# Rotary embedding with tokens on the partitions: queries and keys projected as rows, pairs read reversed, the sums transposed by TensorE

## The chip, the cores and the metric

One core of one Trainium2 chip runs one program. The metric is the device time of one execution in microseconds (us); lower is better. The engines are TensorE (PE, its weight loads PEld), VectorE (DVE), ScalarE (ACT), GpSimd (POOL) and the DMA queues issued from SyncE (SP), ACT and POOL.

## The reference

A transformer block on x of 16 sequences x 256 tokens x 128 channels, all in float32: layer norm, one attention head with rotary embedding over all 128 channels, residual, layer norm, a mixture of 8 experts of which each token takes 2, residual. What matters here is the rotation:

```
def rope_rotate(x):                       # x: [B, T, C]
    cos, sin = cos(freqs), sin(freqs)     # freqs: [T, C], each frequency repeated for two channels
    xp = x.reshape(x.shape[:-1] + (C // 2, 2))
    x_rot = stack((-xp[..., 1], xp[..., 0]), axis=-1).reshape(x.shape)
    return x * cos + x_rot * sin
Q = rope_rotate(x @ Wq + bq)
K = rope_rotate(x @ Wk + bk)
V = x @ Wv + bv
A = causal(Q @ K.T / sqrt(C));  out = softmax(A) @ V @ Wo + bo
```

## The kernel before, in words

The program has two large stages. The attention stage walks over the 16 sequences (256 tokens each, two tiles of 128) and, for each, also routes its tokens to the experts and scatters them to DRAM. The expert stage then runs 39 tiles of 256 rows. The change touches the attention stage alone.

The attention stage is a software pipeline written out by hand: each engine has its own `step(c)`, a fixed list of pieces of work for sequences c, c-1, c-2 and c-3, which it runs in that order; semaphores tie the engines together. `attention_steps` unrolls the first steps, runs a hardware loop of two steps a turn, and unrolls the last ones. An engine runs its instructions strictly in the order of its list, so a piece that waits holds up all that stands behind it.

The path of one sequence c: VectorE takes the statistics (L652, L662), GpSimd the power for the deviation (L1246), ScalarE normalizes (`normalize1`, L1060). TensorE transposes the normalized tokens (`transpose_xn`, L458), ScalarE copies them out of PSUM (`copy_xnT`, L1086), so that channels stand on the partitions. TensorE projects: `project` (L470) is called twice, for keys and for queries, each with two matmuls of 256 columns, one with the weights and one with a copy whose column pairs are swapped (`wqk` holds wq, swapped wq, wk, swapped wk). So the product comes out transposed, channels on the partitions, 256 tokens in the columns, and its rotated partner with it. VectorE adds the bias (a column, `bcol_sb`), multiplies by cosine or sine and writes `rope_a`, `rope_b` (`rope`, L713: four instructions of 256 columns a sequence), then adds the two into `qkT` (`add_rope`, L722). In the next step of TensorE `scores` (L497, masks L500) reads `qkT` straight.

Then, a step of each engine later: VectorE takes the row maxima (`row_max`, L728), ScalarE the exponentials (L1102), TensorE transposes the probabilities (L509), ScalarE copies them (`copy_probT`, L1111), TensorE multiplies by the values (`attend`, L518 to L520), VectorE adds the residual (L743). The values come from `values` (L485, L486): the weights Wv and Wo are folded at the start (`fold_weights`, `copy_folded`), and the folded bias is split into three bf16 rows (`split_crow`), which a matmul of ones adds.

The lists of TensorE and VectorE, in the order of a step c in the middle of the run:

```
PE:  transpose_prob(c-2), values(c-1), transpose_xn2(c-3), attend(c-2), transpose_xn(c), logits(c-3),
     scores(c-1), project K(c), positions(c-3), project Q(c)
DVE: row_sum_inverse(c-2), residual(c-2), ..., row_max(c-1), ..., slot_by_expert(c-3), rope K(c), rope Q(c),
     ..., add_rope(c), ln1_stats(c+3), seen_before_next(c-3)
ACT: exponentials(c-2), normalize2(c-3), copy_probT(c-2), normalize1(c), copy_x2T(c-3), copy_xnT(c),
     copy_v(c-1), rows_high(c-3), gap_exp(c-3)
```

`positions` (L550, L552) are two matmuls of 16 columns for the routing. PSUM has 8 banks; before, keys and queries have a bank each and the values half a bank.

## Time and profile before

| | us |
|---|---|
| median of 3 runs | 297.23 (297.01 to 299.11) |
| the profiled execution | 298.22 |
| its span, first to last instruction | 296.4 |
| attention stage, from the page's slices | about 0 to 136 |
| expert stage | about 150 to 272 |

The profiled execution takes 1.0 us more than the median; 1.8 us of it lie outside the span. Over the whole span VectorE is busy 77%, TensorE 72%, ScalarE 61%, GpSimd 59%. In the timeline an f32 matmul stands as two records, an f32 transpose as one. The busy time of neighbouring instructions on one engine overlaps a little, so a cost on an engine's own time is read from the start of one instruction to the start of the next.

### The profile page before, as it was taken

Reading aid. Unit: us, or ns where it says so; the run is one execution under the profiler, and the core shown is the slowest. Engines: PE = TensorE matmul, PEld = TensorE weight load, DVE = VectorE, ACT = ScalarE, POOL = GpSimd, SP = SyncE. Lnnn points to the kernel's source line nnn. Section 1 sums busy time; section 2 is a strip of 40 time slices with the busy share of each in tenths; the row PEclk is TensorE's granted clock in tenths of the full one; section 3 lists DMA queues with packets and bytes.
Section 4 is the critical chain, followed back from the end, with each engine's and each line's share of the span. In section 5 each row is a group of like instructions: output and inputs, shape, how many; then the busy total and the mean of one; then the engine's idle time right before and its main releaser. Section 6 shows DMA issues by size and latency. Waiting matters only on the chain.

```text
span 296.4 us, 7435 instructions
## 1 busy us (share of the span) xinstructions
PE 214.2 (72%) x1645; PEld 183.2 (62%) x1646; DVE 228.5 (77%) x978; ACT 179.5 (61%) x520; POOL 174.0 (59%) x169
## 2 busy tenths in 40 slices
PE   0778877888887789541069999999999999983000
PEld 0567766776766677430048898898989989872000
DVE  3348999999999999978819888787887878786052
ACT  3226766666666677648027888787878878873000
POOL 6001176677776777777100777777777777778400
PEclk9999999999999999855569999999999999999555
DMA  7999001111111111113643644543443433191198
GB/s 218 274 354 291 7 29 38 48 37 37 44 39 37 47 38 41 43 47 103 121 73 56 93 103 103 98 100 88 93 99 82 98 83 81 53 321 37 54 309 248
DMA packets 49909, 30.85 MB, mean 104 GB/s; under 512 B 35457, under 2 KB 43010, under 8 KB 49890
## 3 DMA queue, kind: packets, MB, share of 16 engines
q1 hardware_dynamic: 40688, 18.93, 26.2%
q0 software_dynamic: 4544, 9.48, 10.3%
q10 hardware_dynamic: 4658, 2.23, 2.5%
q8 instruction: 7, 0.11, 0.2%
q14 instruction: 12, 0.10, 0.2%
HBM read 11.90 MB, written 13.61 MB: 86 GB/s over the span
## 4 chain that ended last, share of the span: by engine, by line
PE 29%; DVE 28%; issue 16%; DMA 9%; ACT 8%; POOL 4%; SPq 2%; ACTq 1%; POOLq 1%; DVEq 1%
PE bank L607 5%; ACT hid L1191 5%; PE bank L609 5%; PE bank L608 5%; DVE rope_a L713 3%; PE bank L622 3%; DVE st L652 3%; PE bank L624 3%; PE bank L623 3%; DVE rope_b L713 3%; POOL ybuf L1290 2%; DMA wf<-ybuf 2%; DVE nmax L728 2%; DMA ybuf<-ys,dest 2%; DVE x_sb L743 2%
## 5 line engine op out<-in xcount | busy, mean ns | idle before, releaser
L1290 POOL DMA_INDIRECT ybuf<-ys,dest x78 | 87.7, 1124 | 48.4 <-ACT ys L1212 26.4
L1191 ACT ACTIVATE hid<-bank,b1c 128x256 f32<-128x256 f32 x156 | 61.2, 475 | 31.3 <-PE bank L609 23.0
L1259 POOL DMA_INDIRECT slots<-rows,slot x64 | 64.3, 1004 | 25.0 <-issue 20.1
L607 PE MATMUL bank<-xtT,whl 128*128 128x256 f16 x156 | 43.4, 278 | 16.4 <-DMA xtT<-slots 13.5
L1025 DVE SCALAR_TENSOR_TENSOR hhl<-hid,hhl 128x1024 f16<-128x1024 f32 x39 | 47.8, 1226 | 1.3
L622 PE MATMUL bank<-hhl,whl 128*128 128x256 f16 x156 | 42.5, 273 | 1.9 <-ACT yT L1201 1.4
L609 PE MATMUL bank<-xtT,whl 128*128 128x256 f16 x156 | 43.3, 277 | 0.0
L608 PE MATMUL bank<-xtT,whl 128*128 128x256 f16 x156 | 43.3, 277 | 0.0
L1023 DVE TENSOR_SCALAR hhl<-hid 128x1024 f16<-128x1024 f32 x39 | 27.8, 712 | 19.7 <-ACT hid L1191 19.7
L623 PE MATMUL bank<-hhl,whl 128*128 128x256 f16 x156 | 42.5, 273 | 0.0
L624 PE MATMUL bank<-hhl,whl 128*128 128x256 f16 x156 | 42.5, 273 | 0.0
L470 PE MATMUL bank<-xnT,wqk_sb 128*128 128x256 f32 x128 | 36.5, 414 | 0.0
L1246 POOL TENSOR_TENSOR rstd<-ve,mhalf 128x4 f32<-128x4 f32 (+1 forms) x19 | 18.0, 949 | 30.3 <-DVE ve L693 30.1
L1060 ACT ACTIVATE xn<-x_sb,shift,rstd 128x128 f32 (+1 forms) x64 | 28.1, 487 | 5.6 <-DVE shift L701 5.1
L607 PEld LDWEIGHTS bank<-xtT,whl 128*128 x156 | 15.5, 99 | 20.0 <-issue 18.2
L1212 ACT ACTIVATE ys<-bank,wgt 128x128 f32<-128x128 f32 x78 | 25.4, 396 | 2.3 <-DMA ybuf<-ys,dest 2.3
L470 PEld LDWEIGHTS bank<-xnT,wqk_sb 128*128 128x128 f32 x128 | 23.5, 202 | 4.4 <-issue 0.5
L1102 ACT ACTIVATE prob<-bank,nmax 128x128 f32<-128x128 f32 (+1 forms) x32 | 13.2, 416 | 14.6 <-DVE nmax L728 14.6
L1201 ACT ACTIVATE yT<-bank,b2c 128x256 f32<-128x256 f32 x39 | 19.2, 491 | 1.9 <-PE bank L624 1.8
L713 DVE SCALAR_TENSOR_TENSOR rope_a<-bank,bcol_sb,cf_sb 128x256 f32<-128x256 f32 x32 | 15.2, 475 | 4.2 <-PE bank L470 4.2
L622 PEld LDWEIGHTS bank<-hhl,whl 128*128 x156 | 15.2, 98 | 4.5 <-issue 2.7
L652 DVE BATCH_NORM_STATS2 st<-x_sb 128x6 f32<-128x128 f32 (+1 forms) x64 | 15.4, 282 | 3.4 <-DMA x_sb<-x 3.1
(135 smaller groups left out, 489.0 us busy)
## 6 DMA issues: line engine op xcount, KB each, us to landing
wf<-w SPq DMA_DIRECT2D x1, 2048.0 KB, 9.5
wf<-ybuf SPq DMA_DIRECT2D x4, 512.0 KB, 6.1
wf<-ybuf SPq DMA_DIRECT2D x8, 256.0 KB, 5.9
out<-x_sb ACTq DMA_DIRECT2D x8, 256.0 KB, 4.2
ybuf<-ys,dest POOLq DMA_INDIRECT x78
slots<-padt SPq DMA_DIRECT2D x8, 133.0 KB, 4.2
slots<-rows,slot POOLq DMA_INDIRECT x64
slots<-padt SPq DMA_DIRECT2D x1, 931.0 KB, 6.1
```

What stands on the lines that cost most here:

```text
L470: mm = nc.tensor.matmul(ps[:, n * SEQ:(n + 1) * SEQ], wqk_sb[:, (first + n) * C:(first + n + 1) * C], xnT[:, par, :], start=True, stop=True)
L607: nc.tensor.matmul(ps_h[c % 2][k], hi, xh, start=True, stop=False)
L608: nc.tensor.matmul(ps_h[c % 2][k], hi, xl, start=False, stop=False)
L609: mm = nc.tensor.matmul(ps_h[c % 2][k], lo, xh, start=False, stop=True)
L622: nc.tensor.matmul(ps_yT, hi, hh, start=(k == 0), stop=False)
L623: nc.tensor.matmul(ps_yT, hi, hl, start=False, stop=False)
L624: mm = nc.tensor.matmul(ps_yT, lo, hh, start=False, stop=(k == HC - 1))
L713: op = nc.vector.scalar_tensor_tensor(out=dst[:, par, n * SEQ:(n + 1) * SEQ], in0=(ps_q, ps_k)[n][:, m * SEQ:(m + 1) * SEQ], scalar=bcol_s ...
L1025: nc.vector.scalar_tensor_tensor(out=hhl[:, c % 3, 1], in0=hid[:, c % 2], scalar=HS, in1=hi, op0=ALU.mult, op1=ALU.subtract).then_inc(hlo_ ...
L1191: op = nc.scalar.activation(hid[:, c % 2, k, :], ps_h[c % 2][k], ACT.Gelu, bias=b1c[:, bass.ds(e, 1), k], scale=1.0 / (XS * WS))
L1259: nc.gpsimd.indirect_dma_start(slots, bass.IndirectOffsetOnAxis(slot[:, par, a, k:k + 1], 0), rows[:, par, a, :], None).then_inc(scat[par] ...
L1290: nc.gpsimd.indirect_dma_start(ybuf, bass.IndirectOffsetOnAxis(dest[:, c % EU, a:a + 1], 0), ys[:, c % 3, a, :], None).then_inc(st_y[c % E ...
```

## The change

Queries and keys are projected the other way round: the transposed tokens are now the stationary operand and the weights `wqkv_sb` (wq and wk side by side, no swapped copies, then the folded value weights) the moving one. The result has tokens on the partitions and 256 columns (query and key channels) for each of the two token tiles. The bias is added as the values' bias was: a matmul of ones with the split rows, now 384 wide (`brow_b`). VectorE multiplies all 512 columns by the cosine in one instruction, and, reading each pair of channels in reverse, by the sine in another; the add writes `qk`. In the next step TensorE transposes `qk` in four pieces and ScalarE copies the 512 columns out into `qkT`. `values` is merged into `project`; the projection now stands ahead of `scores`; the folding of the weights and the split of the bias rows are moved ahead of the first projection, which waits for them and for the bf16 constants.

```diff
-        ps_q = bank[1][:, :]
-        ps_k = bank[2][:, :]
-        ps_v = bank[3][:, 0:SEQ].rearrange("p (a c) -> p a c", a=NT)
+        ps_qk = bank[1][:, :].rearrange("p (a c) -> p a c", a=NT)
+        ps_qk_swapped = ps_qk.rearrange("p a (c two) -> p a c two", two=2)[:, :, :, ::-1]
+        ps_v = bank[2][:, 0:SEQ].rearrange("p (a c) -> p a c", a=NT)
+        ps_qkT = bank[3][:, :]
...
-            sp.dma_start(wqk_sb[:], wqk).then_inc(ld_wqk, 16)
-            sp.dma_start(bcol_sb[:], bcol).then_inc(ld_wqk, 16)
+            sp.dma_start(wqkv_sb[:, 0:2 * C], wqk).then_inc(ld_wqk, 16)
...
-            def project(i, c, ps, first, done, read):
+            def project(i, c):
                 q, par = AU * i + c, c % 2
                 if isinstance(i, int) and c == 0:
-                    pe.wait_ge(ld_wqk, 32)
+                    pe.wait_ge(ld_wqk, 16)
+                    pe.wait_ge(ld_cb, 16)
+                    pe.wait_ge(wvo_ok, 2)
+                    pe.wait_ge(brow_ok, 8)
                 pe.wait_ge(xnT_ok, q + 1)
+                for ps, read, lo, hi, done in ((ps_qk, rope_ok, 0, 2 * C, qk_mm), (ps_v, v_ok, 2 * C, 3 * C, v_mm)):
+                    if not isinstance(i, int) or c >= 1:
+                        pe.wait_ge(read, q)
+                    for a in range(NT):
+                        nc.tensor.matmul(ps[:, a, :], ones_b, brow_b[:, lo:hi], start=True, stop=False)
+                        mm = nc.tensor.matmul(ps[:, a, :], xnT[:, par, a * P:(a + 1) * P], wqkv_sb[:, lo:hi],
+                                              start=False, stop=True)
+                    mm.then_inc(done, 1)
+            def transpose_qk(i, c):
+                q, par = AU * i + c, c % 2
+                pe.wait_ge(qk_ok, q + 1)
                 if not isinstance(i, int) or c >= 1:
-                    pe.wait_ge(read, q)
+                    pe.wait_ge(qkT_ok, q)
                 for n in range(2):
-                    mm = nc.tensor.matmul(ps[:, n * SEQ:(n + 1) * SEQ], wqk_sb[:, (first + n) * C:(first + n + 1) * C],
-                                          xnT[:, par, :], start=True, stop=True)
-                mm.then_inc(done, 1)
+                    for a in range(NT):
+                        at = (NT * n + a) * P
+                        mm = nc.tensor.transpose(ps_qkT[:, at:at + P], qk[:, par, a, n, :], ident)
+                mm.then_inc(qkT_mm, 1)
...
             def scores(i, c):
-                pe.wait_ge(qk_ok, q + 1)
+                pe.wait_ge(qkT_ok, q + 1)
...
             def step(i, c):
                 if has(i, c - 2, B):
                     transpose_prob(i, c - 2)
-                if has(i, c - 1, B):
-                    values(i, c - 1)
...
+                if isinstance(i, int) and c == 0:
+                    fold_weights()
                 if has(i, c, B):
                     transpose_xn(i, c)
-                if isinstance(i, int) and c == 0:
-                    fold_weights()
                 if has(i, c - 3, B):
                     logits(i, c - 3)
                 if has(i, c - 1, B):
+                    transpose_qk(i, c - 1)
+                if has(i, c, B):
+                    project(i, c)
+                if has(i, c - 1, B):
                     scores(i, c - 1)
-                if has(i, c, B):
-                    project(i, c, ps_k, 2, k_mm, rope_k_ok)
                 if has(i, c - 3, B):
                     positions(i, c - 3)
-                if has(i, c, B):
-                    project(i, c, ps_q, 0, q_mm, rope_q_ok)
...
-            def rope(i, c, n):
+            def rope(i, c):
-                dve.wait_ge((q_mm, k_mm)[n], q + 1)
-                for m, dst in enumerate((rope_a, rope_b)):
-                    op = nc.vector.scalar_tensor_tensor(
-                        out=dst[:, par, n * SEQ:(n + 1) * SEQ], in0=(ps_q, ps_k)[n][:, m * SEQ:(m + 1) * SEQ],
-                        scalar=bcol_sb[:, 2 * n + m:2 * n + m + 1], in1=cos_sin[n][m],
-                        op0=ALU.add, op1=ALU.mult)
-                op.then_inc((rope_q_ok, rope_k_ok)[n], 1)
+                dve.wait_ge(qk_mm, q + 1)
+                nc.vector.tensor_tensor(rope_a[:, par, :].rearrange("p (a c) -> p a c", a=NT), ps_qk, cos_t, ALU.mult)
+                nc.vector.tensor_tensor(rope_b[:, par, :].rearrange("p (a c two) -> p a c two", a=NT, two=2),
+                                        ps_qk_swapped, sin_pairs, ALU.mult).then_inc(rope_ok, 1)
...
+            def copy_qkT(i, c):
+                act.wait_ge(qkT_mm, q + 1)
+                if not isinstance(i, int) or c >= 2:
+                    act.wait_ge(s_mm, q - 1)
+                nc.scalar.copy(qkT[:, par, :], ps_qkT).then_inc(qkT_ok, 1)
```

The next two pieces are TensorE's, in a middle step, from the transposes of the normalized tokens on (L458). Before, the scores of the last sequence (L497, masks L500) follow the logits (L539) at once, and the projections (L470) stand behind them, around the two matmuls of `positions` (L550, L552):

```order
L458 MATMUL bank<-cf_sb,xn 128x128 x2
L539 MATMUL bank<-wr_sb,x2T 128x8 x2
L497 MATMUL bank<-qkT 128x128
L500 MATMUL bank<-cb_sb 128x128
L497 MATMUL bank<-qkT 128x256
L500 MATMUL bank<-cb_sb 128x128
L470 MATMUL bank<-xnT,wqk_sb 128x256 x2
L550 MATMUL bank<-chosen,cb_sb 128x16
L552 MATMUL bank<-seen,cb_sb 128x16
L470 MATMUL bank<-xnT,wqk_sb 128x256 x2
```

Now four transposes of `qk` (L488) and the whole projection with its bias rows and the values (L474, L475) stand between the logits (L538) and the scores (L497):

```order
L458 MATMUL bank<-cf_sb,xn 128x128 x2
L538 MATMUL bank<-wr_sb,x2T 128x8 x2
L488 MATMUL bank<-cf_sb,qk 128x128 x4
L474 MATMUL bank<-brow_b,cb_sb 128x256
L475 MATMUL bank<-wqkv_sb,xnT 128x256
L474 MATMUL bank<-brow_b,cb_sb 128x256
L475 MATMUL bank<-wqkv_sb,xnT 128x256
L474 MATMUL bank<-brow_b,cb_sb 128x128
L475 MATMUL bank<-wqkv_sb,xnT 128x128
L474 MATMUL bank<-brow_b,cb_sb 128x128
L475 MATMUL bank<-wqkv_sb,xnT 128x128
L497 MATMUL bank<-qkT 128x128
```

Nothing of the old work that stood behind the scores is left there but `positions`.

ScalarE in one of the last full steps, from the copy of the second norm's transposes (`x2T`) to the exponentials of the next step (`prob`), before:

```order
L1118 COPY x2T<-bank 128x256
L1086 COPY xnT<-bank 128x256
L1093 COPY v_sb<-bank 128x256
L1126 CAST rows<-xn 128x2x128
L1133 ACTIVATE eg<-gap 128x2
L1102 ACTIVATE prob,rsum<-bank,nmax 128x128
```

and now:

```order
L1122 COPY x2T<-bank 128x256
L1083 COPY xnT<-bank 128x256
L1097 COPY qkT<-bank 128x512
L1130 CAST rows<-xn 128x2x128
L1137 ACTIVATE eg<-gap 128x2
L1090 COPY v_sb<-bank 128x256
L1106 ACTIVATE prob,rsum<-bank,nmax 128x128
```

The copy of `qkT` is new and the copy of the values has moved behind the gap's exponential (`eg`).

## Rows read from the trace of the kernel before

**Rows 1.** Busy by stretch, one step: length, PE, PEld, DVE, ACT, POOL, clock, DMA
```profile
61.67:68.55 6.88, 5.61 (x39) 4.80 (x39) 6.67 (x44) 4.49 (x14) 4.96 (x5) 1.00 0.12 40
```

**Rows 2.** Timeline of VectorE, one step: start, length, line, operation, tiles, count, idle before
```profile
68.55 0.62 DVE L728 TENSOR_REDUCE nmax<-bank 128x1 f32<-128x128 f32 x2
...
70.05 0.47 DVE L713 SCALAR_TENSOR_TENSOR rope_a<-bank,bcol_sb,cf_sb 128x256 f32<-128x256 f32 x1
...
71.62 0.15 DVE L848 TENSOR_TENSOR rows<-wfirst,eg 128x2 f32<-128x2 f32 x1
...
72.09 0.68 DVE L722 TENSOR_TENSOR qkT<-rope_a,rope_b 128x512 f32<-128x512 f32 x1
72.69 0.48 DVE L652 BATCH_NORM_STATS2 st<-x_sb 128x6 f32 x2
...
75.47 0.62 DVE L728 TENSOR_REDUCE nmax<-bank 128x1 f32<-128x128 f32 x2
```

**Rows 3.** Timeline of ScalarE, the same step
```profile
69.33 0.37 ACT L1102 ACTIVATE prob<-bank,nmax 128x128 f32<-128x128 f32 x1 [0.98 <-DVE nmax L728]
...
70.31 0.88 ACT L1060 ACTIVATE xn<-x_sb,shift,rstd 128x128 f32 x2
71.10 0.46 ACT L1111 COPY probT<-bank 128x384 f32<-128x384 f32 x1
71.46 0.88 ACT L1060 ACTIVATE xn<-x_sb,shift,rstd 128x128 f32 x2
```

**Rows 4.** Timeline of TensorE, the same step
```profile
69.38 0.17 PE L550 MATMUL bank<-chosen,cb_sb 128*128 128x16 bf16 x1 [1.27 <-DVE seen L816]
...
69.51 1.10 PE L470 MATMUL bank<-xnT,wqk_sb 128*128 128x256 f32 x4
70.44 0.49 PE L509 MATMUL bank<-cf_sb,prob 128*128 128x128 f32 x3
70.77 0.22 PE L485 MATMUL bank<-crow_b,cb_sb 128*128 128x128 bf16 x1
...
71.44 0.40 PE L530 MATMUL bank<-cf_sb,xn 128*128 128x128 f32 x2
71.67 0.42 PE L518 MATMUL bank<-v_sb,probT 128*128 128x128 f32 x2
...
72.39 0.44 PE L458 MATMUL bank<-cf_sb,xn 128*128 128x128 f32 x2
72.67 0.59 PE L539 MATMUL bank<-wr_sb,x2T 128*128 128x8 f32 x4
73.11 0.47 PE L497 MATMUL bank<-qkT 128*128 128x128 f32 x2
...
73.96 0.22 PE L500 MATMUL bank<-cb_sb 128*128 128x128 bf16 x1
```

**Rows 5.** Timeline: row maxima of the first, the second and the last sequence
```profile
20.17 0.62 DVE L728 TENSOR_REDUCE nmax<-bank 128x1 f32<-128x128 f32 x2 [3.46 <-PE bank L500]
...
26.36 0.61 DVE L728 TENSOR_REDUCE nmax<-bank 128x1 f32<-128x128 f32 x2
...
121.81 0.61 DVE L728 TENSOR_REDUCE nmax<-bank 128x1 f32<-128x128 f32 x2
```

**Rows 6.** Timeline of the start: the constants' DMA issue, the first projection
```profile
4.81 6.11 SPq L382 DMA_DIRECT2D cb_sb<-cb  x1
...
9.26 3.78 PE L470 MATMUL bank<-xnT,wqk_sb 128*128 128x256 f32 x8
```

**Rows 7.** DMA issues: size, median us from issue to landing
```profile
cb_sb<-cb SPq DMA_DIRECT2D x1, 128.0 KB, 10.0
```

**Rows 8.** Busy by stretch behind the last scores, columns as in rows 1
```profile
121.00:122.00 1.00, 0.00 (x0) 0.00 (x0) 1.00 (x12) 1.00 (x4) 0.80 (x1) 1.00 0.20 68
122.00:123.00 1.00, 0.19 (x2) 0.13 (x2) 1.00 (x8) 1.00 (x6) 0.91 (x2) 1.00 0.20 68
123.00:124.00 1.00, 0.48 (x2) 0.48 (x3) 1.00 (x11) 0.47 (x3) 0.90 (x1) 0.56 0.00 0
```

More of the change, by code:

```diff
@@ L43 @@
 XS, WS, HS = 64.0, 64.0, 16.0
-CF_COS_Q, CF_SIN_Q, CF_COS_K, CF_SIN_K = 0, SEQ, 2 * SEQ, 3 * SEQ
+CF_COS, CF_SIN = 0, 2 * SEQ
 CF_ID = 4 * SEQ
@@ L61, with block_kernel @@
 EXPERT_TURNS = (TILES - 1 - EXPERT_HEAD) // EXPERT_UNROLL
-def block_kernel(nc, x, wqk, wvT, wo, bcol, bv, bo, wr, w1, b1, w2, b2, cf, cb, out):
+def block_kernel(nc, x, wqk, wvT, wo, bqk, bv, bo, wr, w1, b1, w2, b2, cf, cb, out):
     ctx = ExitStack()
@@ L200, in block_kernel @@
         ident = cf_sb[:, CF_ID:CF_ID + P]
-        cos_sin = [(cf_sb[:, CF_COS_Q:CF_COS_Q + SEQ], cf_sb[:, CF_SIN_Q:CF_SIN_Q + SEQ]),
-                   (cf_sb[:, CF_COS_K:CF_COS_K + SEQ], cf_sb[:, CF_SIN_K:CF_SIN_K + SEQ])]
+        cos_t, sin_t = (cf_sb[:, at:at + 2 * SEQ].rearrange("p (a c) -> p a c", a=NT) for at in (CF_COS, CF_SIN))
+        sin_pairs = sin_t.rearrange("p a (c two) -> p a c two", two=2)
         ident_b = cb_sb[:, CB_ID:CB_ID + P]
@@ L472, in project @@
-                mm.then_inc(done, 1)
-            def values(i, c):
-                q, par = AU * i + c, c % 2
-                pe.wait_ge(xnT_ok, q + 1)
-                if isinstance(i, int) and c == 0:
-                    pe.wait_ge(wvo_ok, 2)
-                    pe.wait_ge(ld_cb, 16)
-                    pe.wait_ge(crow_ok, 8)
-                if not isinstance(i, int) or c >= 1:
-                    pe.wait_ge(v_ok, q)
-                for a in range(NT):
-                    nc.tensor.matmul(ps_v[:, a, :], ones_b, crow_b[:], start=True, stop=False)
-                    mm = nc.tensor.matmul(ps_v[:, a, :], xnT[:, par, a * P:(a + 1) * P], wvo[:], start=False, stop=True)
-                mm.then_inc(v_mm, 1)
+                    for a in range(NT):
+                        at = (NT * n + a) * P
+                        mm = nc.tensor.transpose(ps_qkT[:, at:at + P], qk[:, par, a, n, :], ident)
@@ L555, in fold_weights @@
             def fold_weights():
-                pe.wait_ge(ld_wv, 48)
+                pe.wait_ge(ld_wv, 64)
                 pe.wait_ge(bvb_ok, 2)
                 nc.tensor.matmul(ps_wvo, wvT_sb[:], wo_sb[:], start=True, stop=True)
-                nc.tensor.matmul(ps_crow, bvb[:], wo_sb[:], start=True, stop=False)
-                nc.tensor.matmul(ps_crow, onesf[:], bo_sb[:], start=False, stop=True).then_inc(wvo_mm, 1)
+                nc.tensor.matmul(ps_brow[:, 0:2 * C], onesf[:], bqk_sb[:], start=True, stop=True)
+                nc.tensor.matmul(ps_brow[:, 2 * C:3 * C], bvb[:], wo_sb[:], start=True, stop=False)
+                nc.tensor.matmul(ps_brow[:, 2 * C:3 * C], onesf[:], bo_sb[:], start=False, stop=True).then_inc(wvo_mm, 1)
             def step(i, c):
@@ L922, in step @@
             def step(i, c):
+                if isinstance(i, int) and c == 0:
+                    split_brow()
                 last = isinstance(i, int) and c - 2 == B - 1
@@ L1137, in copy_folded @@
                 act.wait_ge(wvo_mm, 1)
-                nc.scalar.copy(wvo[:], ps_wvo).then_inc(wvo_ok, 1)
-                nc.scalar.copy(crow[:], ps_crow).then_inc(wvo_ok, 1)
+                nc.scalar.copy(brow[:], ps_brow).then_inc(wvo_ok, 1)
+                nc.scalar.copy(wqkv_sb[:, 2 * C:3 * C], ps_wvo).then_inc(wvo_ok, 1)
             def weights_high(n):
@@ L1163, in step @@
                     copy_x2T(i, c - 3)
+                if isinstance(i, int) and c == 0:
+                    copy_folded()
                 if has(i, c, B):
                     copy_xnT(i, c)
-                if isinstance(i, int) and c == 0:
-                    copy_folded()
                 if has(i, c - 1, B):
-                    copy_v(i, c - 1)
+                    copy_qkT(i, c - 1)
                 if has(i, c - 3, B):
@@ L1176, in step @@
                     gap_exp(i, c - 3)
+                if has(i, c, B):
+                    copy_v(i, c)
             attention_steps(act, step, 0, 3)
@@ L1307, in constants @@
     cf = np.zeros((P, CF_N), np.float32)
-    for at, t in ((CF_COS_Q, cos * scale), (CF_SIN_Q, sin * scale), (CF_COS_K, cos), (CF_SIN_K, sin)):
-        cf[:, at:at + SEQ] = t
+    for at, t in ((CF_COS, cos), (CF_SIN, sin)):
+        t = t.T.reshape(NT, P, 1, C).transpose(1, 0, 2, 3)
+        cf[:, at:at + 2 * SEQ] = np.concatenate([t * scale, t], axis=2).reshape(P, 2 * SEQ)
     cf[:, CF_ID:CF_ID + P] = np.eye(P)
```

75 lines of the change are left out of this document (35 added, 40 removed).

## The prediction

> **What bounds the kernel now.** I first read the busy time of one attention step, cut from one row maximum to the next. VectorE works 6.67 of the 6.88 us, TensorE 5.61, ScalarE 4.49, and the granted clock is 1.00, the upper level of 2.4 GHz [rows 1]. So the step is VectorE's list, end to end.
>
> Then I read the three engines' timelines of a neighbouring step for the loop that goes through all of them, because a pipeline in fixed order has a second limit: the way from the row maximum of one sequence to that of the next. It starts at 68.55 [rows 2]. ScalarE's exponentials start at 69.33, the second normalization at 70.31, the copy of the transposed probabilities at 71.10 [rows 3]; TensorE multiplies by the values at 71.67, transposes the next tokens at 72.39, makes the logits at 72.67 and starts the next scores at 73.11, whose last mask matmul begins at 73.96 and lasts 0.22 [rows 4]. So the scores are there at 74.18, while VectorE comes to that row maximum at 75.47 [rows 2]. The loop is 74.18 - 68.55 = 5.63 us long, the list 6.92: the loop has 1.29 us to spare, and that is the margin to which I hold the change.
>
> **The change part by part.**
>
> VectorE. Removed: four products of 256 columns, from 70.05 to 71.62, 1.57 us, so 0.39 each [rows 2]. Added: two of 512 columns out of PSUM; no such row exists. The add of 512 columns out of SBUF takes 0.60 (72.09 to 72.69) [rows 2], two of the old products 0.78; so one costs 0.60 to 0.78. I take 0.66, nearer the add, since it saves one instruction's fixed part. Two make 1.32, and VectorE's list shrinks by 0.25 us a step (from 0.01 to 0.37). The reversed pairs have no row either: at equal rate nothing, at half rate about 0.55 more. The Trainium skill, VectorE: DVE Perf Modes, section on mode 1x, says that the baseline mode takes float32, odd strides and PSUM operands as they come; by it the reversed product costs what the plain one costs, and no run so far shows it. Either way it hardly counts. The add ends at 72.09 + 0.68 [rows 2], that is 4.22 us behind the row maximum; with the shorter products 3.97. TensorE comes to the new transposes only at 4.56 (73.11 - 68.55), so 0.59 us of cover stand there, and a half-rate read fits into them.
>
> TensorE, sums. Removed: four f32 matmuls of 256 columns. Two of them fill 69.51 to 70.44, 0.93 us [rows 4], so 1.86 a step. Added: four transposes; three fill 70.44 to 70.77, 0.33 us [rows 4], so 0.44. Added: two f32 matmuls of 256 columns, 0.93, each with a bias matmul of the same width. Values and their bias take 0.67 (70.77 to 71.44) [rows 4] at 128 columns; doubled, 1.34. So queries and keys take 0.93 to 1.34; I take 1.25, nearer the same pairing. The values stay at 0.67. TensorE works about 0.2 us a step less than before, and is not the fullest engine.
>
> TensorE, order. This is what decides. Before, the scores came right behind the logits, and the projections filled the time behind them, in which VectorE was still on its way to the row maximum. Now the four transposes (0.44) and the whole projection (1.25 + 0.67 = 1.92) stand between logits and scores, in the loop: 2.36 us against a margin of 1.29. What leaves the loop is little: the values stood between the transposes of the probabilities and attend, but attend waits for the copy that ends at 71.56 [rows 3] and starts at 71.67, so at most 0.11 comes back. The loop becomes 5.63 + 2.36 - 0.04 = 7.95 us, with a third of that 0.11. VectorE's list, 6.92 - 0.25 = 6.67, is now the shorter one. Behind the waiting row maximum stand the routing pieces, the next rope and the add; none of them is missed by TensorE before 4.56 us, as above. The scores also wait for ScalarE's new copy of 512 columns; the row for 384 columns says 0.46 [rows 3], so some 0.6. It starts when the transposes are done and has the 1.92 us of the projection to hide in. If the projection stood behind the scores it would lie open with its two hand-overs, some 0.9 us. ScalarE's list grows from 4.49 to about 5.0 of 7.95 and stays loose. The copy of the values, moved to the end of the list, has until the next attend, and delays no exponential, which waits for the row maximum.
>
> Over the run: from the second row maximum to the last, 121.81 - 26.36 = 95.45 us for 14 steps [rows 5]. Thirteen full steps of 7.95 are 103.35. In the last no projection (1.92) and no token transposes (0.28) are left, but the copy is open (some 0.7): 6.45. Together 109.8, so +14.35. The first step, 6.19 us [rows 5], has no second normalization (0.79) and no logits (0.44) in its loop: 6.7 to 7.3; at 7.0, +0.8.
>
> The start. The first projection now waits for the bf16 constants, which land at 4.81 + 10.0 = 14.8 [rows 6, 7], behind the bulk of x; with half of the projection's weights to load I take 14.3. Before, it began at 9.26. The folded weights and the split rows, three times as wide, have to be there too; I take them to be earlier than that, and keep the upper end below for the case that they are not. At the start TensorE is slow: four 256-column matmuls took 3.78 us [rows 6] against 1.86. So from there: queries and keys 2.3, rope 1.3, the small aggregates and the add 0.9, transposes 0.9, the next projection 1.9 to 3.8 (at 2.9), scores 1.1 to 1.8 (at 1.4) reach the first row maximum at about 24.0 instead of 20.17 [rows 5]: +3.8 (from +2.0 to +5.5).
>
> The clock. In the new step TensorE is done with the scores just ahead of the row maximum, and then has only the positions matmuls until the transposes of the probabilities, 1.85 us behind it (70.44 - 68.55) [rows 4, 2]; thin work follows up to attend at 3.1. In the steps before, the longest such hole was 1.27 us and the clock stayed at 1.00 [rows 4, 1]. Behind the last scores, two microseconds with one pair of positions matmuls were enough for the clock to fall to 0.5, the 1.2 GHz level [rows 8]. The new hole lies between. Lower end: nothing. Upper end: the loop's TensorE work (attend 0.72, transposes 0.28, logits 0.44, then 0.44, 1.92 and 1.07 = 4.87) at half rate in all 14 steps, +68. The steps of before are the nearest row in kind, so I take less than one such step, +3.5.
>
> The sum: 14.35 + 0.8 + 3.8 + 3.5 = +22.5 us. The tail behind the last row maximum and the expert stage have the same work and get nothing. On the profiled execution, 298.22, that makes 320.7; on the median, 1.0 us lower, 319.7: I say 320. With the clock up throughout it would be 316.
>
> **The rivals.**
>
> *VectorE stays the bound* (faster). If the projection and the transposes hid, the step would be the list, 0.25 us shorter, 16 times: -4 us, 293. It decides as soon as the loop is under 6.67 us, so as soon as 1.28 of the 2.36 us inserted lie beside other work. For it speaks that VectorE is the fullest engine [rows 1]; against it that TensorE's order leaves nothing beside it: logits, transposes, projection and scores are one queue. The Trainium skill, Perfetto Trace Analysis, section Identifying the Most-Contended Engine, takes the engine with the highest occupancy as the one to relieve first; by that rule this would be the outcome. 3 in 100.
>
> *The loop is shorter than I add up*: weight loads overlap better, the bias matmuls are nearly free (0.93 instead of 1.25), hand-overs are tighter. At 7.4 us a step it is 14 x 0.55 = 7.7 us less, and without the clock's 3.5: 308 to 309. 15 in 100.
>
> *The clock falls again and again.* One step in three with the whole 4.87 us at half rate is 14 / 3 x 4.87 = 23 us on top of 316: 339; one in six 327. For it speaks the fall behind the last scores [rows 8]; against it that each new step also has almost five dense microseconds. 24 in 100.
>
> *No change*: loop and list happen to meet at about 6.9 us, which needs 1.1 us of error in the loop and a start that costs nothing. 3 in 100.
>
> **How the numbers follow.** My forecast, a loop of about 7.95 us with the clock mostly up, holds 55 in 100, between 312 and 326. The range from 310 to 338 leaves out the two cases at the low end, part of the short loop and the frequent falls. About 1% is what a measurement of this kernel tells from no change. Faster by more than that: 0.03; within it: 0.03; slower: 0.94.
>
> **What would show it.** Row maxima 7.8 to 8.1 us apart; VectorE idle ahead of each of them by some 1.2 us, released by the masks' matmul; the two products at 0.66 from start to start; the first row maximum near 24; TensorE running logits, transposes, projection and scores without a gap. I am wrong if VectorE has no wait at the row maximum, if the transposes wait for the add, or if the clock's column shows 0.5 in many steps.

## The result and the profile after

The changed kernel takes 321.0 us (median of 4 runs, 320.17 to 321.8) where the kernel before took 297.38 (4 runs, 297.01 to 299.11): a ratio of 1.078, 95% interval 1.074 to 1.082. The forecast was 320.0, with 310 to 338 around it. The profiled execution took 320.42 us, with a span of 318.6 and a mean granted clock of 0.888; before it was 298.22, 296.4 and 0.909. Of each version's runs, those more than 1.5% above its fastest are left out of comparisons; in one version below that leaves one run of four.

The row maxima (L725; L728 before) cut the span into the pieces in which the prediction was made:

| piece | before, us | changed, us | difference |
|---|---|---|---|
| start to first row maximum | 20.17 | 23.71 | +3.54 |
| first step | 6.19 | 7.20 | +1.01 |
| fourteen steps to the last row maximum | 95.45 | 115.50 | +20.05 |
| behind the last row maximum | 174.59 | 172.19 | -2.40 |
| span | 296.4 | 318.6 | +22.2 |

The fourteen steps are of two kinds. The busy time by stretch, columns as in [rows 1], of two neighbouring steps, and then of pieces of about 2 us of the same two:

```profile
72.33:79.98 7.65, 5.82 (x41) 4.58 (x41) 6.37 (x41) 5.03 (x15) 4.48 (x5) 1.00 0.10 36
79.98:89.36 9.38, 7.08 (x41) 6.13 (x41) 6.64 (x41) 4.92 (x15) 5.45 (x7) 0.82 0.09 29
...
72.33:74.00 1.67, 0.24 (x3) 0.18 (x3) 1.67 (x12) 0.98 (x5) 1.37 (x2) 1.00 0.12 41
...
79.98:82.00 2.02, 0.38 (x4) 0.32 (x5) 1.98 (x12) 1.05 (x5) 1.52 (x3) 1.00 0.06 21
82.00:84.00 2.00, 1.38 (x9) 1.17 (x9) 2.00 (x10) 2.00 (x6) 0.61 (x1) 0.78 0.14 47
84.00:86.00 2.00, 2.00 (x12) 2.00 (x11) 1.09 (x6) 0.51 (x2) 1.54 (x2) 0.50 0.10 34
86.00:88.00 2.00, 2.00 (x13) 1.69 (x13) 1.57 (x14) 0.99 (x3) 0.61 (x2) 0.87 0.10 34
```

Against the 6.67 of 6.88 us of [rows 1], VectorE now works 6.37 of 7.65: its list no longer fills the step. In the second step the granted clock goes to 0.50, the level of 1.2 GHz, between about 83 and 86.5 us, and the step is 1.73 us longer. Six of the fourteen steps are like that (9.09, 9.39, 9.38, 9.40, 9.41 and 9.01 us); in the middle of the stage it is every second one.

The two steps differ already before the clock falls. ScalarE's exponentials start 0.65 us behind the row maximum of 72.33, and 0.79 behind that of 79.98:

```profile
72.98 0.37 ACT L1106 ACTIVATE prob<-bank,nmax 128x128 f32<-128x128 f32 x1 [1.10 <-DVE nmax L725]
...
80.77 0.37 ACT L1106 ACTIVATE prob<-bank,nmax 128x128 f32<-128x128 f32 x1 [1.24 <-DVE nmax L725]
```

The second ones are the first piece of a turn of ScalarE's hardware loop. Five of the fourteen steps are of this kind (those from 47.56, 62.94, 79.98, 96.98 and 114.03), and four of the six long ones are among them. The kernel before has the same difference, 0.78 in the step of [rows 2, 3] and 0.65 in the one ahead of it, and yet its steps take 6.92 and 6.88 us.

TensorE's timeline of the step at full clock, against [rows 4]:

```profile
73.95 0.55 PE L509 MATMUL bank<-cf_sb,prob 128*128 128x128 f32 x3 [0.59 <-ACT prob L1106]
74.87 0.44 PE L529 MATMUL bank<-cf_sb,xn 128*128 128x128 f32 x2 [0.36 <-ACT xn L1057]
75.23 0.49 PE L517 MATMUL bank<-v_sb,probT 128*128 128x128 f32 x2
...
76.01 0.44 PE L458 MATMUL bank<-cf_sb,xn 128*128 128x128 f32 x2
76.28 0.59 PE L538 MATMUL bank<-wr_sb,x2T 128*128 128x8 f32 x4
76.73 0.64 PE L488 MATMUL bank<-cf_sb,qk 128*128 128x128 f32 x4
77.20 0.27 PE L474 MATMUL bank<-brow_b,cb_sb 128*128 128x256 bf16 x1
77.31 0.60 PE L475 MATMUL bank<-wqkv_sb,xnT 128*128 128x256 f32 x2
77.75 0.27 PE L474 MATMUL bank<-brow_b,cb_sb 128*128 128x256 bf16 x1
...
78.29 0.22 PE L474 MATMUL bank<-brow_b,cb_sb 128*128 128x128 bf16 x1
...
78.95 0.39 PE L497 MATMUL bank<-qkT 128*128 128x128 f32 x2
...
79.72 0.22 PE L500 MATMUL bank<-cb_sb 128*128 128x128 bf16 x1
```

From attend (L517, 75.23) to the last mask (L500, 79.72) there is no gap. Between transposes of q and k (L488) and scores (L497) lies the projection, 77.20 to 78.95. VectorE's timeline of the step, against [rows 2], then its line for the row maximum from the page (busy and mean, then idle before it and what ended that), and ScalarE's copy of qkT:

```profile
73.81 0.67 DVE L709 TENSOR_TENSOR rope_a<-bank,cf_sb 128x512 f32<-128x512 f32 x1
74.41 0.67 DVE L710 TENSOR_TENSOR rope_b<-bank,cf_sb 128x512 f32<-128x512 f32 x1
75.00 0.14 DVE L845 TENSOR_TENSOR rows<-wfirst,eg 128x2 f32<-128x2 f32 x1
...
75.47 0.67 DVE L718 TENSOR_TENSOR qk<-rope_a,rope_b 128x512 f32<-128x512 f32 x1
...
79.98 0.62 DVE L725 TENSOR_REDUCE nmax<-bank 128x1 f32<-128x128 f32 x2 [1.06 <-PE bank L500]
```
```profile
L725 DVE TENSOR_REDUCE nmax<-bank 128x1 f32<-128x128 f32 (+1 forms) x32 | 10.0, 353 | 26.0 <-PE bank L500 26.0
```
```profile
77.40 0.58 ACT L1097 COPY qkT<-bank 128x512 f32<-128x512 f32 x1 [0.55 <-PE bank L488]
```

VectorE waits 1.06 us ahead of the row maximum, and 26.0 us over the run, always for the last mask matmul. The add (L718) is over at 76.14, ahead of the transposes at 76.73, so they don't wait for it. The copy of qkT ends at 77.98, inside the projection: the transposes wait for TensorE's own list, the scores for the projection.

The chain that ended last says the same; before, it was 29% TensorE and 28% VectorE:

```profile
PE 56%; ACT 13%; issue 9%; DMA 9%; DVE 5%; POOL 3%; SPq 2%; ACTq 1%; POOLq 0%; DVEq 0%
```

At the start, the first projection and the first row maximum, against [rows 5, 6]:

```profile
14.08 0.37 PE L474 MATMUL bank<-brow_b,cb_sb 128*128 128x256 bf16 x1 [3.96 <-DMA cb_sb<-cb]
```
```profile
23.71 0.62 DVE L725 TENSOR_REDUCE nmax<-bank 128x1 f32<-128x128 f32 x2 [4.75 <-PE bank L500]
```

### The profile page after: what moved, and what is told of

Read it like the earlier page. It is cut to its first block, busy times and chain, and to the rows that moved or that the text cites. A ratio compares the mean times of both kernels' runs of the same rounds, so it can differ in the third digit from the quotient of the medians.

```text
span 318.6 us, 7490 instructions
## 1 busy us (share of the span) xinstructions
PE 226.1 (71%) x1679; PEld 188.9 (59%) x1680; DVE 225.2 (71%) x946; ACT 187.5 (59%) x536; POOL 174.2 (55%) x169
## 4 chain that ended last, share of the span: by engine, by line
PE 56%; ACT 13%; issue 9%; DMA 9%; DVE 5%; POOL 3%; SPq 2%; ACTq 1%; POOLq 0%; DVEq 0%
PE bank L475 8%; PE bank L605 5%; PE bank L607 5%; PE bank L606 5%; ACT hid L1197 4%; ACT prob L1106 4%; PE bank L620 3%; PE bank L621 3%; PE bank L622 3%; PE bank L497 3%; PE bank L488 3%; DMA cb_sb<-cb 3%; PE bank L538 3%; ACT xn L1057 3%; POOL ybuf L1296 2%
## 5 line engine op out<-in xcount | busy, mean ns | idle before, releaser
L475 PE MATMUL bank<-wqkv_sb,xnT 128*128 128x256 f32 (+1 forms) x128 | 32.0, 366 | 0.0
L725 DVE TENSOR_REDUCE nmax<-bank 128x1 f32<-128x128 f32 (+1 forms) x32 | 10.0, 353 | 26.0 <-PE bank L500 26.0
L475 PEld LDWEIGHTS bank<-wqkv_sb,xnT 128*128 128x128 f32 x128 | 21.4, 210 | 5.1 <-issue 1.3
L474 PE MATMUL bank<-brow_b,cb_sb 128*128 128x256 bf16 (+1 forms) x64 | 16.9, 264 | 4.0 <-DMA cb_sb<-cb 4.0
L509 PE MATMUL bank<-cf_sb,prob 128*128 128x128 f32 x48 | 9.1, 301 | 12.7 <-ACT prob L1106 12.7
```

Of the source, the lines that this page charges most:

```text
L475: mm = nc.tensor.matmul(ps[:, a, :], xnT[:, par, a * P:(a + 1) * P], wqkv_sb[:, lo:hi], start=False, stop=True)
```

## The experiments

Two questions: is it TensorE's order that costs, and not the new layout of q and k (the transposes, the copy, the reversed read, VectorE's list); and where do the six long steps come from?

**The order alone, in the kernel before.** Only the step list of TensorE is altered:

```diff
-                if has(i, c - 1, B):
-                    scores(i, c - 1)
                 if has(i, c, B):
                     project(i, c, ps_k, 2, k_mm, rope_k_ok)
+                    project(i, c, ps_q, 0, q_mm, rope_q_ok)
+                if has(i, c - 1, B):
+                    scores(i, c - 1)
                 if has(i, c - 3, B):
                     positions(i, c - 3)
-                if has(i, c, B):
-                    project(i, c, ps_q, 0, q_mm, rope_q_ok)
```

> The kernel before with only TensorE's order altered: both projections of c (K and Q) stand ahead of the scores of c-1, as the changed kernel has it; no transposes, no copy, no reversed read, four products as before. Theory A: the scores come some 1.8 us later in a step, the way from row maximum to row maximum becomes 5.63 + 1.8 = 7.4 us against VectorE's 6.9, so 13 or 14 steps by +0.5 = +7 us, and more if the clock falls: 304 to 315 us. Theory B (TensorE's order doesn't matter, the layout of q and k with its transposes and reversed read does): no change, 296 to 299 us.

Measured: 312.35 us, 1.050 times the kernel before (1.048 to 1.053). The step at full clock is 7.41 us, or 7.54 where the exponentials open a turn of the loop; two of the fourteen, both of the latter kind, fell and took 8.86 and 8.83. Busy time by stretch of one of each:

```profile
52.90:60.33 7.43, 5.93 (x39) 5.00 (x39) 6.74 (x43) 4.44 (x14) 5.26 (x6) 1.00 0.12 39
60.33:69.19 8.86, 7.18 (x39) 6.39 (x39) 6.78 (x43) 4.34 (x14) 5.97 (x7) 0.81 0.09 31
```

With the old layout, four products and no transposes, the order by itself makes 14.7 of the 23.6 us. The first row maximum moved too, from 20.17 to 23.46, though this kernel's first projection doesn't wait for the constants: the second projection, at the lower clock from 18.71 to 22.28, stands ahead of the first scores.

**The projection behind the scores, in the changed kernel.**

```diff
                 if has(i, c - 1, B):
                     transpose_qk(i, c - 1)
-                if has(i, c, B):
-                    project(i, c)
                 if has(i, c - 1, B):
                     scores(i, c - 1)
+                if has(i, c, B):
+                    project(i, c)
```

> The changed kernel with TensorE's order altered in one place: project(c) stands behind scores(c-1) instead of ahead of it. Same instructions, same work. Theory A (mine: TensorE's way from one row maximum to the next is the bound, and the projection in the middle of it is most of the excess): what then stands between the transposes of q and k and the scores is ScalarE's copy, 0.58 us with its release, instead of 1.75 us of projection, so the warm loop goes from 7.65 to about 6.7 us, just at VectorE's list of 6.4 to 6.7 us; with the hole smaller the clock should fall less often. 15 steps by -0.95, and -5 to -10 for the clock: 297 to 309 us, 303 in the middle. Theory B (VectorE's list, lengthened by the add in the way or the reversed read, is the bound): no change, 318 to 323 us. Theory C (the clock alone, falling whatever the order): the loop shortens but every second step still falls by 1.7 us: 305 to 310 us.

Measured: 350.95 us in the middle of four runs from 343.77 to 364.57; the one that counts, 343.77, is 23 above the changed kernel. All three theories miss. In the profile, of a run of 350.29, most steps take 10 to 11 us. ScalarE's timeline of one that began with a row maximum at 65.66:

```profile
68.34 0.37 ACT L1090 COPY v_sb<-bank 128x256 f32<-128x256 f32 x1 [4.34 <-PE bank L475]
68.61 0.37 ACT L1106 ACTIVATE prob<-bank,nmax 128x128 f32<-128x128 f32 x1
```

The copy of the values stands at the end of ScalarE's step and waits for the projection; the next step's exponentials stand behind it. With the projection moved, they start 2.95 us behind the row maximum instead of 0.65, TensorE idles longer, and the mean clock of that step goes to 0.75. Whether this queue is the whole reason was the next question.

**The same, with the copy of the values moved along.** ScalarE's copy of v goes behind copy_qkT of the next step:

```diff
                 if has(i, c - 1, B):
                     copy_qkT(i, c - 1)
+                if has(i, c - 1, B):
+                    copy_v(i, c - 1)
...
-                if has(i, c, B):
-                    copy_v(i, c)
```

> The run with project behind the scores, with ScalarE's order mended: copy_v(c-1) stands in the next step behind copy_qkT(c-1), instead of copy_v(c) at the end of the step. In that run copy_v waited for the projection that had been put behind the scores (4.34 and 2.52 us idle ahead of L1090), and the exponentials stood behind it. Theory A (the loss of 30 us came of that queue alone): the exponentials start 0.65 us behind the row maximum again, the step from row maximum to row maximum is 6.7 us at VectorE's list, the granted clock is mostly 1.00: 297 to 307 us. Theory B (a projection behind the scores costs by itself, as through the clock, whichever queue it blocks): 330 to 350 us.

Measured: 305.03 us, 1.025 (1.021 to 1.029). One line of ScalarE's list was worth some 39 us (343.77 - 305.03). The middle steps take 6.82 to 7.0 us, the clock is 1.00 in them, and VectorE's wait ahead of the row maxima goes from 26.0 to 4.7 us (its groups by line):

```profile
L725 DVE TENSOR_REDUCE nmax<-bank 128x1 f32<-128x128 f32 (+1 forms) x32 | 9.9, 352 | 4.7 <-PE bank L500 4.4
```

**Only the values behind the scores.** The projection is split; q and k stay ahead, v goes behind positions, with the same move of the copy:

```diff
                 if has(i, c, B):
-                    project(i, c)
+                    project(i, c, 0)
                 if has(i, c - 1, B):
                     scores(i, c - 1)
                 if has(i, c - 3, B):
                     positions(i, c - 3)
+                if has(i, c, B):
+                    project(i, c, 1)
...
```

> The changed kernel with only the projection of the values (0.67 us) moved behind scores and positions, and with ScalarE copying v in the next step behind copy_qkT; the projection of q and k stays ahead of the scores. Theory A (each microsecond of TensorE's list that stands between two row maxima is a microsecond of the step until VectorE's list of 6.6 to 6.7 us takes over): the warm step goes from 7.65 to 7.0 us, 14 by -0.65 = -9, and the clock falls in fewer steps or in none, -5 to -10: 302 to 308 us, 305 in the middle. If only the clock counted and it still fell in every second step: 312 us. Theory B (the scores wait for ScalarE's copy of qkT, not for the projection): the step stays at 7.6 and the time at 318 or more.

Measured: 304.79 us, 1.026 (1.021 to 1.031). The steps take 6.95 and 7.12 us in turn, none of the fourteen falls, and the wait ahead of the row maxima is 12.8 us:

```profile
66.57:73.52 6.95, 5.74 (x41) 4.67 (x41) 6.35 (x40) 4.83 (x15) 4.84 (x6) 1.00 0.11 39
73.52:80.64 7.12, 5.72 (x41) 4.65 (x41) 6.38 (x40) 4.83 (x15) 5.08 (x6) 1.00 0.11 38
```

7.65 less the 0.66 us of the values is 6.99: what is taken out of TensorE's list between two row maxima comes off the step nearly one for one.

**The whole change, ordered for VectorE's list.** The transposes of q and k stand straight behind attend, the scores ahead of the projection, positions between its two parts; ScalarE copies qkT ahead of xnT and v one step later; the constants are loaded early.

```diff
+                if has(i, c - 1, B):
+                    transpose_qk(i, c - 1)
                 if has(i, c, B):
                     transpose_xn(i, c)
                 if has(i, c - 3, B):
                     logits(i, c - 3)
                 if has(i, c - 1, B):
-                    transpose_qk(i, c - 1)
-                if has(i, c, B):
-                    project(i, c)
-                if has(i, c - 1, B):
                     scores(i, c - 1)
+                if has(i, c, B):
+                    project(i, c, 0)
                 if has(i, c - 3, B):
                     positions(i, c - 3)
+                if has(i, c, B):
+                    project(i, c, 1)
...
```

> A version of the changed kernel that keeps all its instructions and orders them for VectorE's list: TensorE does the transposes of q and k straight behind attend, the scores ahead of the projection, the projection of q and k ahead of positions and that of v behind them; ScalarE copies qkT ahead of xnT and copies v of the step before; cb_sb is loaded early. Theory A (only the order made the change slower; VectorE's list is shorter by 0.25 us a step than before): the step is 6.5 to 6.7 us against 6.7 to 6.9 before, the start 1 to 2 us later than before: 293 to 300 us, 296. Theory B (the transposes, the copy and the reversed read cost by themselves, whatever the order): above 304 us.

Measured: 296.75 us (12 runs) against 297.64 (23 runs) of the kernel before beside it: 0.9965 (0.9938 to 0.9993), a gain of about 0.3%, below the 1% held as a difference here, and 24 us below the changed kernel. The middle steps take 6.61 and 6.76 us, 0.2 less than before:

```profile
62.15:68.76 6.61, 5.90 (x42) 4.58 (x41) 6.33 (x41) 4.84 (x15) 4.97 (x5) 1.00 0.12 41
68.76:75.52 6.76, 6.04 (x44) 4.70 (x42) 6.48 (x43) 4.84 (x15) 4.98 (x5) 1.00 0.12 40
```

All transposes, the copy and the reversed read are in this version, so none of them makes it slower by itself; with this order they cost nothing. Its fifteen steps sum to 100.87 us against 101.64 before: the 0.2 us of the middle steps are partly spent in the first one, 7.27 against 6.19.

**The add earlier in VectorE's list,** on top of that version: add_rope behind rows_weight_second.

```diff
-                     (shifts, -2), (slot_by_expert, -3), (rope, 0), (rows_weight_second, -3), (slot_picked, -3),
-                     (ln1_mean_var, 2), (rows_weight_difference, -3), (slot_rows, -3), (add_rope, 0),
+                     (shifts, -2), (slot_by_expert, -3), (rope, 0), (rows_weight_second, -3), (add_rope, 0), (slot_picked, -3),
+                     (ln1_mean_var, 2), (rows_weight_difference, -3), (slot_rows, -3),
```

> The version with early transposes, with VectorE's add_rope moved forward in its list as well, behind rows_weight_second (three small operations of other tiles and one of the next layer norm now stand behind it, some 0.7 us). Theory A: where the way from row maximum over rope, add, transposes, copy and scores to the next row maximum is the bound (about 3.8 + 0.6 + 0.75 + 1.3 = 6.45 us), the step shortens by up to 0.3 us until VectorE's list holds it: 290 to 299 us, at most 0.3 us a step below the version without it. Theory B (VectorE's list already sets the step): the same time as without it, within 1 us.

Measured: 298.85 us, 1.003 (1.000 to 1.006): no gain, 2 us more if anything. Steps of 6.62 and 6.97 us alternate. The shorter kind is where it was, which agrees with VectorE's list holding it by then. The longer ones are again those whose exponentials open a turn, now 0.35 above the others instead of 0.15; why is not shown.

**One more operation on VectorE,** in the changed kernel:

```diff
...
                                         ALU.add).then_inc(qk_ok, 1)
+                nc.vector.tensor_tensor(extra[:], rope_a[:, par, :], rope_b[:, par, :], ALU.add)
```

> The changed kernel with one more VectorE operation a step behind the add of rope (512 FP32 columns from SBUF, a sum that nobody reads, about 0.66 us; 16 of them). Theory A: VectorE waits 1.06 us in a warm step and more in a cold one for TensorE's last mask matmul, so the operation is taken out of that wait: 319 to 324 us. Theory B (VectorE's list sets the step): 16 by 0.66 = +10.6, 330 to 333 us.

Measured: 323.58 us (322.52 to 324.88). VectorE's groups by line, of the operation and of the row maximum:

```profile
L721 DVE TENSOR_TENSOR extra<-rope_a,rope_b 128x512 f32<-128x512 f32 x16 | 10.9, 682 | 0.0
...
L727 DVE TENSOR_REDUCE nmax<-bank 128x1 f32<-128x128 f32 (+1 forms) x32 | 9.9, 352 | 21.2 <-PE bank L501 21.2
```

10.9 us of work were added, and from the first row maximum to the last the stage took 122.64 us, against 122.70 without them. They cost nothing there: VectorE's waits gave them up, the one ahead of the row maxima 4.8 us (26.0 to 21.2), those for attend and the logits another 5.3 (3.3 and 2.0, both gone). The 2.6 us of the whole time lie behind the last row maximum, where this profile took 174.9 us against 172.2.

**The second product in plain order:**

```diff
-                                        ps_qk_swapped, sin_pairs, ALU.mult).then_inc(rope_ok, 1)
+                                        ps_qk.rearrange("p a (c two) -> p a c two", two=2), sin_pairs, ALU.mult).then_inc(rope_ok, 1)
```

> The changed kernel with the second product of rope reading q and k in plain order instead of with the pairs reversed, so that the sines meet the wrong partner; everything else as it was. Theory A (the reversed read costs what the plain one costs, and would be covered by TensorE's logits anyway): the product takes 0.60 us from start to start as before, time within 1 us of the changed kernel's 321. Theory B (reversed pairs read slower, and VectorE's list counts): the product gets shorter and the time falls by 16 times what it saves, as 4 to 9 us at half rate.

Measured: 323.2 us (321.83 to 325.07). The time is not lower; it is 2.2 us above the 321 from which theory A allowed 1, and this profile took 176.9 us behind the last row maximum against 172.2. The product from start to start is 0.59, as the reversed one is:

```profile
73.30 0.68 DVE L710 TENSOR_TENSOR rope_b<-bank,cf_sb 128x512 f32<-128x512 f32 x1
73.89 0.15 DVE L845 TENSOR_TENSOR rows<-wfirst,eg 128x2 f32<-128x2 f32 x1
```

**TensorE kept busy.** Eight matmuls whose result nobody reads, behind positions, in the changed kernel:

```diff
                 if has(i, c - 3, B):
                     positions(i, c - 3)
+                if has(i, c - 1, B):
+                    for _ in range(8):
+                        nc.tensor.matmul(bank[0][:, SEQ:2 * SEQ], ones_b, cb_sb[:, 0:SEQ], start=True, stop=True)
```

> The changed kernel with eight matmuls of 256 BF16 columns added behind positions in every step that has scores; they write the half of bank 0 that nobody reads, and fill some 0.9 us of the hole in which TensorE waits for the row maximum and the exponentials. They compute nothing. Theory A (the six long steps of 9.0 to 9.4 us are the clock's falls, and the falls come of the hole): the granted clock stays at 1.00 in the loop, every step takes 7.65 us, six by -1.7: 321 - 10 = 311 us, 309 to 313. Theory B (the long steps come from something else, as a second wait that returns every second step because buffers alternate): they stay, 321 to 330 us with the added work. If the clock falls all the same: 321 or a little more.

Measured: 314.52 us, 1.055 (1.053 to 1.057). From the first row maximum to the last, by stretch:

```profile
23.78:137.86 114.08, 94.66 (x711) 75.88 (x709) 93.67 (x558) 74.02 (x220) 64.17 (x65) 1.00 0.12 40
```

The clock is 1.00 throughout, no step is above 7.94, and the stage is 8.6 us shorter although TensorE does more. That shows that the clock makes the six long steps, and that its fall follows from what TensorE does in the hole. Two neighbouring steps:

```profile
69.42:77.11 7.69, 6.49 (x49) 5.26 (x49) 6.40 (x41) 5.03 (x15) 4.84 (x6) 1.00 0.10 35
77.11:85.03 7.92, 6.44 (x49) 5.21 (x49) 6.48 (x40) 5.03 (x15) 5.06 (x6) 1.00 0.10 34
```

The second is of the kind whose exponentials open a turn. With the clock up, those five steps take 7.75 to 7.94 us and the eight others ahead of the last 7.56 to 7.69, so part of the 1.73 us above is not the clock's. Against the same steps here, the six that fell are 1.42 to 1.52 us longer, 8.8 in all; the eight that did not fall are 0.2 us longer here in all, which is what the fillers cost. The time came out above the 309 to 313 expected, because 10 us had been put on the clock and because this profile took 176.8 us behind the last row maximum against 172.2.

**The constants earlier.** The load of cb_sb ahead of load_x(2):

```diff
+            sp.dma_start(cb_sb[:].bitcast(mybir.dt.uint16), cb).then_inc(ld_cb, 16)
             load_x(2)
             sp.dma_start(cf_sb[:, 0:CF_ID], cf[:, 0:CF_ID]).then_inc(ld_rope, 16)
             load_x(4)
-            sp.dma_start(cb_sb[:].bitcast(mybir.dt.uint16), cb).then_inc(ld_cb, 16)
```

> The changed kernel with one line of SyncE's list moved: the load of cb_sb stands behind the load of wqkv_sb, ahead of load_x(2), instead of behind load_x(4). The first projection started at 14.08 us and was released by cb_sb; the split of the biases was done at 12.66. Theory A (the landing of cb_sb set the start): project(0) starts at 12.7 to 13.0, the first row maximum comes at 22.4 instead of 23.7, all later steps as they were: -1.3, 319.7 us (319 to 320.5). Theory B (the start is set by the split of the biases or by the rope table, which now lands later): no change, 321 us or a little more.

Measured: 323.06 us (321.99 to 323.68), not less. The projection did start earlier, released by the last split of the biases, and the first row maximum came at 22.57:

```profile
12.62 0.37 PE L474 MATMUL bank<-brow_b,cb_sb 128*128 128x256 bf16 x1 [2.83 <-DVE brow_b L898]
```

So it was run again beside the changed kernel itself, on one chip.

> The changed kernel itself, to stand on one chip beside the run with the early load of cb_sb. Expected 321 us (320 to 322); more than 322 would mean that this chip or hour is slower behind the attention stage, since in the traces so far the part behind the last row maximum took from 172 to 177 us with the same instructions.

> The load of cb_sb moved ahead once more, beside the changed kernel on one chip, in five rounds. The first row maximum came 1.14 us earlier in the first run of it, and yet its time was 2 us above the changed kernel's. Theory A (the part behind the last row maximum scatters by some 2 us and hid the gain): 0.5 to 1.5 us below the changed kernel's median here. Theory B (the early load costs something later by itself): at or above it by 1 to 2 us, and the part behind the last row maximum is again longer than the changed kernel's.

Measured: 321.27 us for the changed kernel (321.04 to 325.27) and 322.29 with the early load (320.24 to 324.7): no difference that these runs resolve. In the changed kernel's own second profile the first projection starts at 13.90 and yet the first row maximum comes at 22.41, earlier than in either profile with the early load (22.57 and 23.40):

```profile
22.41 0.62 DVE L725 TENSOR_REDUCE nmax<-bank 128x1 f32<-128x128 f32 x2 [3.62 <-PE bank L500]
```

There TensorE's second projection ran at full rate, 19.62 to 21.38, where it took from 20.22 to 22.68 in the first profile. Of the 1.30 us between these two profiles of one program 0.18 are the projection's earlier start; the rest goes with the clock, and is about as much as the load's place could bring. The part behind the last row maximum took 173.6 and 176.6 us in this pair, but also 176.9 in the run with the plain read, whose load is late: whether the early load costs anything there stays open.

## Why the prediction came out

The direction and the longer loop were right, and the clock was not. That the time is only 1.0 us off is luck in part: three terms that were off cancel in it. Of the prediction's signs, VectorE's wait and what ends it, TensorE's order without a gap and the first row maximum near 24 came as said; but none of the fourteen steps lies between 7.8 and 8.1 us, the products took 0.60 us instead of 0.66, and of its signs of being wrong one came true: the clock is at 0.5 in six steps.

*The bound moves from VectorE's list to TensorE's way from row maximum to row maximum.* Shown: VectorE got a wait of 1.06 us where the prediction said some 1.2, for the masks' matmul; 10.9 us more of VectorE's work cost that stage nothing; the same order in the kernel before makes a step of 7.41, the 5.63 of [rows 2, 4] plus 1.78; and the version with the transposes and the projection out of the way takes the whole slowdown back.

*The step.* 7.95 was forecast. At full clock 7.65 was measured in the step shown, and up to 7.94, with the fillers, where the exponentials open a turn. In the step shown, queries and keys take 1.09 (77.20 to 78.29) instead of 1.25, since a bias matmul of 256 columns adds only 0.11; the transposes start 4.40 behind the row maximum instead of 4.56; the scores and masks take 0.99 instead of 1.07. Without the clock's falls the fourteen steps grew by 20.05 - 8.8 = 11.3 us; the term was 14.35. The transposes (0.47 for 0.44), the values (0.66 for 0.67), the cover over the copy and over the add, and the last step (6.34 for 6.45) were close. The first step gave +1.0 for +0.8.

*VectorE's products.* 0.60 each for 0.66, nearer the add than taken; plain 0.60, reversed 0.59, and 0.59 in the kernel that reads both plain. The Trainium skill, VectorE: DVE Perf Modes, section on mode 1x, has the baseline mode take odd strides and PSUM operands as they come. The trace agrees: plain and reversed differ by 0.01 us.

*The start.* +3.54 for +3.8, and the projection at 14.08 for 14.3, released by cb_sb as said. But the landing is not what the +3.54 hangs on alone: the kernel before with only the order changed has +3.3 without that wait, and moving the load brought no time. The size came out in this profile (the changed kernel's second one has +2.2), its cause only in part.

*The clock.* This is the term that failed. It was put at +3.5, "less than one such step", because no step of before had fallen. It measured about +8.8: six steps, each 1.42 to 1.52 us above the same step with the fillers. (The hole was also read a little short: 70.44 - 68.55 is 1.89, not 1.85; the sum doesn't use it.) The rival *the clock falls again and again* had the kind of event right and its number too low (one in three at most), and its price too high: 4.87 us, for all of TensorE's work at half rate, where in the step shown the clock was back at 86.58 us, when the projection began: attend, two sets of transposes and the logits ran at half rate, the projection and the scores did not.

*The tail.* Nothing was forecast, and -2.4 was measured. Behind the last row maximum the instructions are the same in all kernels here but for eight fillers in one, and that part took from 172.2 to 177.3 us in their profiles, 172.2 and 173.6 in the changed kernel's own two; so nothing shows the -2.4 to be the change's.

In sum 11.3 for 14.35 in the steps, 8.8 for 3.5 in the clock and -2.4 for nothing in the tail nearly cancel: the total was closer than its parts.

*The rivals.* VectorE did not stay the bound. The rule in the Trainium skill, Perfetto Trace Analysis, section Identifying the Most-Contended Engine, that goes by the highest occupancy names VectorE also in the changed step. The trace does not bear it out: VectorE is busy 6.37 of 7.65 us there, TensorE 5.82 and its weight loads 4.58, and yet the extra operation cost the stage nothing, so the loop decides and not that share. The shorter loop (7.4) was half right: 7.65 lies between it and the forecast.

## What to carry to other kernels

In a software pipeline in fixed order, hold each change against two limits: the fullest engine's list, and the loop from one hand-over to the same hand-over of the next item; work that stands in that loop costs the step nearly in full; the same work just behind it costs nothing as long as no engine's list fills the step. When an instruction is moved, look at once for the one that waits for it at the end of another engine's list: the copy of the values cost some 39 us by its place alone. And when a loop opens a hole on TensorE, price the clock as a number of falls times what one costs, and test with filler matmuls how much of a long step is the clock's.

## What the hardware showed unexpectedly

In the middle of the stage the clock fell in every second step, though the steps hold the same instructions. These are the steps whose exponentials open a turn of the loop, and in them TensorE's transposes come later behind the row maximum, at 1.83 and 3.00 us in the step from 79.98:

```profile
81.81 0.55 PE L509 MATMUL bank<-cf_sb,prob 128*128 128x128 f32 x3 [0.81 <-ACT prob L1106]
82.98 0.56 PE L529 MATMUL bank<-cf_sb,xn 128*128 128x128 f32 x2 [0.62 <-ACT xn L1057]
```

In the step from 72.33, shown further up, they come at 1.62 and 2.54. In the first 2 us behind the row maximum TensorE is busy 0.57 us in this step and 0.36 in the other.

In five more profiles with this order (the changed kernel again, both with the early load, the extra operation, the plain read) all five steps of that kind fell. But the step before the last fell too, in all six profiles, with 0.57 us of work in these 2 us and the transposes at 1.62 or 1.63; and in the first profile the step from 38.47 fell, also with 0.57, and the one from 47.56 behind it kept its clock with 0.34. So the loop's turn goes with the fall, and what decides it is not shown. A fall cost about 1.5 us.

The same program's clock was up at 19.62 us in one execution and not yet at 20.22 in another, and its first row maximum came at 22.41 and at 23.71 us. In the profile with the plain read, and in the second one with the early load, the late part of the expert stage also has matmuls of up to 448 and 447 ns (L631, median 273), where the changed kernel's own two profiles have at most 301; behind the last row maximum those two are 3 us or more longer.
